# Edge weights multiplied into the dst one-hots on ScalarE, place one-hots in one comparison per batch, window sums and outputs later in the step

**Profile.** One profiled execution on the slowest core, in us unless ns is written; L12 is line 12 of the kernel. 1 busy time (PEld: TensorE's weight loads), 2 busy tenths in 40 slices (PEclk: granted clock), 3 DMA queues, 4 the chain that ended last, 5 costly groups with the idle time before them and its releaser, 6 DMA issues.

```text
span 2177.6 us, 50643 instructions
## 1 busy us (share of the span) xinstructions
PE 1771.1 (81%) x14437; PEld 1578.5 (72%) x14437; DVE 1766.9 (81%) x4539; ACT 1102.8 (51%) x2581; POOL 1676.5 (77%) x997
## 2 busy tenths in 40 slices
PE   2588888898888889888888888888888888889870
PEld 2477777787777778777777877777787777777860
DVE  5589888888787888879788887878788787888844
ACT  3365545555554555545454554545455454555520
POOL 3188888888887887878788787878878787888850
PEclk8799999999999999999999999999999999999975
DMA  8655555555555555555555555545545555555426
GB/s 240 192 94 90 81 82 88 78 82 89 82 84 81 83 79 83 81 79 90 79 79 85 77 81 79 90 78 80 85 76 86 80 83 79 89 74 84 54 25 238
DMA packets 302323, 198.01 MB, mean 91 GB/s; under 512 B 111012, under 2 KB 268981, under 8 KB 301480
## 3 DMA queue, kind: packets, MB, share of 16 engines
q0 software_dynamic: 139968, 63.11, 32.0%
q1 hardware_dynamic: 160396, 126.30, 21.0%
q10 hardware_dynamic: 1626, 4.59, 0.7%
HBM read 114.20 MB, written 80.31 MB: 89 GB/s over the span
## 4 chain that ended last, share of the span: by engine, by line
PE 66%; DVE 18%; issue 9%; DMA 1%; ACT 1%; SPq 1%; DVEq 1%
PE Mr_ps L1052 18%; PE Or_ps L1062 16%; PE R_ps L1029 10%; DVE area_x L824 9%; PE Ms_ps L994 9%; PE Ys_ps L1004 9%; PE TC_ps L1043 4%; DVE xb_sb L832 3%; DVE OH L810 1%; DVE xb_sb L955 1%; DVE rank L796 1%; PE TC_ps L1018 1%; DVE area_g L752 1%; DMA area_g<-table 1%; PE TC_ps L1016 1%
## 5 line engine op out<-in xcount | busy, mean ns | idle before, releaser
L651 POOL DMA_INDIRECT table<-area_g,index x972 | 1655.5, 1703 | 419.7 <-issue 231.4
L1052 PE MATMUL Mr_ps<-area_x 125*128 125x128 f32 x3136 | 471.2, 289 | 212.0 <-DVE area_x L824 207.3
L1052 PEld LDWEIGHTS Mr_ps<-area_x 125*128 125x128 f32 x3136 | 391.7, 193 | 308.2 <-DVE area_x L824 294.1
L832 DVE TENSOR_TENSOR xb_sb<-xb_sb,Or_ps 128x384 f32<-128x384 f32 (+1 forms) x480 | 281.8, 587 | 244.2 <-PE Or_ps L1062 243.9
L1062 PE MATMUL Or_ps<-G_r,area_x 128*128 128x128 f32 x3136 | 455.8, 285 | 9.6 <-DVE xb_sb L832 9.6
L824 DVE SCALAR_TENSOR_TENSOR area_x<-ramp,area_x 125x128 f32<-125x128 f32 x1568 | 451.5, 345 | 0.0
L1029 PE MATMUL R_ps<-OH,pay 128*101 128x512 bf16 (+1 forms) x1920 | 446.6, 342 | 3.2 <-DVE OH L810 2.4
L543 ACT COPY area_x<-Mr_ps 128x384 f32<-128x384 f32 (+1 forms) x480 | 243.4, 507 | 390.5 <-PE Mr_ps L1052 356.3
L1062 PEld LDWEIGHTS Or_ps<-G_r,area_x 128*128 128x128 f32 x3136 | 402.2, 197 | 11.2 <-issue 10.5
L810 DVE TENSOR_SCALAR OH<-wide,pos,valid 128x1226 bf16<-128x1226 f16 x640 | 386.5, 605 | 0.1
L994 PE MATMUL Ms_ps<-area_g,X_s 128*97 128x128 f32 x1944 | 282.3, 282 | 68.3 <-issue 63.5
(11 more groups left out here) (114 smaller groups left out, 1015.6 us busy)
## 6 DMA issues: line engine op xcount, KB each, us to landing
src_bc<-src_by_chunk_rows SPq DMA_DIRECT2D x162, 384.0 KB
ea_s<-in_edge_attr_dram SPq DMA_DIRECT2D x162, 96.0 KB
table<-area_g,index POOLq DMA_INDIRECT x972
ea_r<-in_edge_attr_dram SPq DMA_DIRECT2D x32, 320.0 KB
table<-zeros SPq DMA_DIRECT2D x3, 3136.0 KB, 15.3
G_s<-g_rows SPq DMA_DIRECT2D x162, 32.0 KB, 3.4
area_h<-table SPq DMA_DIRECT2D x7, 448.0 KB, 7.0
area_x<-table SPq DMA_DIRECT2D x7, 448.0 KB, 10.8
```

Source lines behind the costliest of these rows:

```text
L651: pool.indirect_dma_start(tables[r], bass.IndirectOffsetOnAxis(index[:, s, k:k + 1], 0), rows[:, s, k, 0:F], None, bounds_check=bound, oob ...
L832: dve.tensor_tensor(xb_sb[:, h0:h0 + k, :], xb_sb[:, h0:h0 + k, :], Or_ps[:, 0:k * P].rearrange("p (k c) -> p k c", c=P), ALU.add).then_in ...
L1052: last = pe.matmul(Mr_ps[:, i * P:(i + 1) * P], XT[0:SLOTS, (par + s) % 2, h0 + i - HIS[s], 0:P], LW[0:SLOTS, (par + 1 + j) % 2, i, :], st ...
```

**Starting point.**

- time before, median of 3 runs: 2182.36 us (2181.84 to 2183.59)
- the profiled execution: 2179.4 us, span 2177.6 us
- busy: TensorE: 1771.1 us, 81%
- busy: VectorE: 1766.9 us, 81%
- busy: GpSimd: 1676.5 us, 77%
- busy: ScalarE: 1102.8 us, 51%
- granted TensorE clock from 180 to 2080 us: 0.96 to 0.97
- stretch 640 to 1560 us: 920 us, 73 evictions of the slots, one per step

**Reference program.**

```python
h = jnp.maximum(_layernorm(x, axis=-1), 0.0)
msg_x = norm[:, None] * h[col]                                   # norm = edge_weight, col = dst
agg = jax.ops.segment_sum(msg_x, row, num_segments=N_NODES)      # row = src
agg_e = jax.ops.segment_sum(norm[:, None] * edge_attr, row, num_segments=N_NODES)
x = x + jnp.concatenate([agg, agg_e], axis=1) @ W + b
```

**Change tried.** ScalarE multiplies the edge weights into the dst one-hots in place, with one activation per block (`weigh`), where VectorE had multiplied them into the place one-hots with one instruction per block. VectorE makes the place one-hots of a batch in one comparison (`make_L`). The last sums of a step (j + 2) and the outputs that follow move into the next step, on all three engines. ScalarE's copies of Mr and Ms change their order. New semaphores D_set, weighed and L_set carry the order between the engines.

```diff
...
@@ -536,6 +538,15 @@
                     act.wait_ge(Mr_ready, n * NB + PER * (s - 1 if s >= 2 else s + STEPS - 1) - (NB if s < 2 else 0))
                 act.copy(XT[0:SLOTS, (par + s) % 2, 0:h, WIN_R:XW], TC_ps[0:SLOTS, 0:h * TC].rearrange("p (h c) -> p h c", c=TC)).then_inc(T_set, 1)
 
+            def weigh(n, par, j):
+                h0, k = HB[j]
+                s = j // PER
+                act.wait_ge(D_set, n * STEPS + s + 1)
+                for i in range(k):
+                    at = XT[0:SLOTS, (par + s) % 2, h0 + i - HIS[s], :]
+                    last = act.activation(at[:, 0:P], at[:, 0:P], ACT.Copy, scale=at[:, WIN_R + D:WIN_R + D + 1])
+                last.then_inc(weighed, 1)
+
             def copy_Mr(n, par, j):
                 k = HB[j][1]
                 act.wait_ge(Mr_ready, n * NB + j + 1)
@@ -550,17 +561,20 @@
                 routes = not (fixed and n == TURNS)
                 for s in range(STEPS):
                     j, t = PER * s, n * STEPS + s
-                    if s and two:
-                        copy_Mr(n, par, j - 1)
-                    elif before:
-                        copy_Mr(n - 1, 1 - par, NB - 1)
                     if scatters(n, s):
                         copy_Ms(n, s, 0)
                     if two:
                         copy_T(n, par, s)
                     if scatters(n, s):
                         copy_rows(n, s, 0)
+                    if s and two:
+                        copy_Mr(n, par, j - 1)
+                    elif before:
+                        copy_Mr(n - 1, 1 - par, NB - 1)
+                    if scatters(n, s):
                         copy_Ms(n, s, 1)
+                    if two:
+                        weigh(n, par, j)
                     if prep and s == 0:
                         pieces_1(n + 1, 1 - par)
                     if prep and s == 2:
@@ -570,11 +584,14 @@
                     if scatters(n, s):
                         copy_rows(n, s, 1)
                     if two:
+                        weigh(n, par, j + 1)
                         copy_Mr(n, par, j + 1)
                     if scatters(n, s + 1):
                         scale(t + 1, (s + 1) % STEPS, (par + s + 1) % 2)
                     if routes:
                         keep_slots(n, par, s)
+                    if two:
+                        weigh(n, par, j + 2)
 
             def drain():
                 copy_Mr(TURNS, TURNS % 2, NB - 1)
@@ -582,6 +599,7 @@
             def one(main):
                 def head():
                     act.sem_inc(T_set, STEPS)
+                    act.sem_inc(weighed, NB)
                     act.sem_inc(Mr_set, NB)
                     pieces_1(0, 0)
                     pieces_2(0, 0)
@@ -813,17 +831,15 @@
                 h, xs = HIS[s + 1] - HIS[s], (par + s) % 2
                 dve.wait_ge(T_set, n * STEPS + s + 1)
                 dve.tensor_tensor(XT[0:SLOTS, xs, 0:h, 0:WIN_R], ramp[0:SLOTS, 0:WIN_R].unsqueeze(1).to_broadcast([SLOTS, h, WIN_R]),
-                                  XT[0:SLOTS, xs, 0:h, WIN_R + V:WIN_R + V + 1].to_broadcast([SLOTS, h, WIN_R]), ALU.is_equal)
-
-            def make_LW(n, par, j):
+                                  XT[0:SLOTS, xs, 0:h, WIN_R + V:WIN_R + V + 1].to_broadcast([SLOTS, h, WIN_R]), ALU.is_equal).then_inc(D_set, 1)
+
+            def make_L(n, par, j):
                 h0, k = HB[j]
                 s = j // PER
+                at = h0 - HIS[s]
                 dve.wait_ge(Mr_ready, n * NB + j - 1)
-                for i in range(k):
-                    at = XT[0:SLOTS, (par + s) % 2, h0 + i - HIS[s], :]
-                    last = dve.scalar_tensor_tensor(LW[0:SLOTS, (par + 1 + j) % 2, i, :], ramp[0:SLOTS, :], at[:, XW - 1:XW],
-                                                    at[:, WIN_R + D:WIN_R + D + 1].to_broadcast([SLOTS, P]), ALU.is_equal, ALU.mult)
-                last.then_inc(LW_set, 1)
+                dve.tensor_tensor(L_r[0:SLOTS, (par + 1 + j) % 2, 0:k, :], ramp[0:SLOTS, :].unsqueeze(1).to_broadcast([SLOTS, k, P]),
+                                  XT[0:SLOTS, (par + s) % 2, at:at + k, XW - 1:XW].to_broadcast([SLOTS, k, P]), ALU.is_equal).then_inc(L_set, 1)
 
             def add_O(n, j):
                 h0, k = HB[j]
@@ -847,11 +863,11 @@
                         make_OH(n, par, k + 1)
                     if two:
                         make_D(n, par, s)
-                        make_LW(n, par, j)
+                        make_L(n, par, j)
                     if s and two:
-                        add_O(n, j - 1)
+                        add_O(n, j - 2)
                     elif before:
-                        add_O(n - 1, NB - 1)
+                        add_O(n - 1, NB - 2)
                     if routes:
                         make_OH(n, par, k + 2)
                     if prep and s == 0:
@@ -861,29 +877,33 @@
                         pieces_rest(n + 1, 1 - par)
                     if prep and s == 3:
                         pieces_3(n + 1, 1 - par)
+                    if s and two:
+                        add_O(n, j - 1)
+                    elif before:
+                        add_O(n - 1, NB - 1)
                     if two:
-                        make_LW(n, par, j + 1)
+                        make_L(n, par, j + 1)
                     if scatters(n, s + 1):
                         make_X(t + 1, n + (s == STEPS - 1), (s + 1) % STEPS, (par + s + 1) % 2)
                     if routes:
                         make_OH(n, par, k + 3)
                     if prep and s in (1, 2, 3):
                         pick(n + 1, s - 1)
-                    if two:
-                        add_O(n, j)
-                        make_LW(n, par, j + 2)
                     if scatters(n, s + 1):
                         make_S(t + 1, (s + 1) % STEPS, (par + s + 1) % 2)
+                    if two:
+                        make_L(n, par, j + 2)
                     if prep and s == STEPS - 1:
                         make_pos(n + 1, 1 - par)
                     if two:
-                        add_O(n, j + 1)
+                        add_O(n, j)
                     if routes and s < STEPS - 1:
                         make_OH(n, par, k + RC)
                     elif prep:
                         make_OH(n + 1, 1 - par, 0)
 
             def drain():
+                add_O(TURNS, NB - 2)
                 add_O(TURNS, NB - 1)
 
             def count_passes():
@@ -899,7 +919,8 @@
 
             def one(main):
                 def head():
-                    dve.sem_inc(LW_set, NB)
+                    dve.sem_inc(D_set, STEPS)
+                    dve.sem_inc(L_set, NB)
                     dve.sem_inc(O_added, NB)
                     places(0, 0, 1)
                     make_H(0)
@@ -1046,10 +1067,11 @@
             def window_sum(n, par, j):
                 h0, k = HB[j]
                 s = j // PER
-                pe.wait_ge(LW_set, n * NB + j + 1)
+                pe.wait_ge(weighed, n * NB + j + 1)
+                pe.wait_ge(L_set, n * NB + j + 1)
                 pe.wait_ge(Mr_set, n * NB + j)
                 for i in range(k):
-                    last = pe.matmul(Mr_ps[:, i * P:(i + 1) * P], XT[0:SLOTS, (par + s) % 2, h0 + i - HIS[s], 0:P], LW[0:SLOTS, (par + 1 + j) % 2, i, :], start=True, stop=True)
+                    last = pe.matmul(Mr_ps[:, i * P:(i + 1) * P], XT[0:SLOTS, (par + s) % 2, h0 + i - HIS[s], 0:P], L_r[0:SLOTS, (par + 1 + j) % 2, i, :], start=True, stop=True)
                 last.then_inc(Mr_ready, 1)
 
             def window_out(n, half, par, j):
@@ -1075,16 +1097,25 @@
                     if two:
                         back(n, par, s)
                     if s and two:
-                        window_out(n, half, par, j - 1)
+                        window_out(n, half, par, j - 2)
                     elif before:
-                        window_out(n - 1, None, 1 - par, NB - 1)
+                        window_out(n - 1, None, 1 - par, NB - 2)
                     if routes:
                         route(n, par, k)
                     if scatters(n, s):
                         messages(n, s, 0)
+                    if s and two:
+                        window_sum(n, par, j - 1)
+                    elif before:
+                        window_sum(n - 1, 1 - par, NB - 1)
+                    if scatters(n, s):
                         sum_same(n, par, s, 1)
                     if routes:
                         route(n, par, k + 1)
+                    if s and two:
+                        window_out(n, half, par, j - 1)
+                    elif before:
+                        window_out(n - 1, None, 1 - par, NB - 1)
                     if prep and s in (1, 2, 3):
                         count_before(n + 1, s - 1, n, s)
                     if two:
@@ -1098,11 +1129,10 @@
                         window_out(n, half, par, j)
                     if routes:
                         route(n, par, k + 3)
```

(15 more changed lines are left out.)

**Forecast.** The prediction took TensorE as the limit before, and a ScalarE-TensorE ring of 12.5 us per step after. Its terms summed as 2182 + 80 (ring) - 30 (irregular steps) = 2232 us, range 2150 to 2285 us, slower 0.72.

**Effect.** New time over old: 1.0396, so slower.

| | before | after |
|---|---|---|
| time, median | 2182.1 us | 2269.01 us |
| ratio | | 1.0396 (95% interval 1.0378 to 1.0414) |
| span of the profiled execution | 2177.6 us | 2267.9 us |
| busy: ScalarE | 1102.8 us | 1536.3 us |
| busy: VectorE | 1766.9 us | 1617.8 us |

A forecast was written before the change was run, and what follows sets the result against it.

The forecast's parts named there:

- a pause of 1.6 us per step for VectorE: TensorE's wait before a step's last three sums, for VectorE's weighted one-hots (0.88 us) and the output's addition; the change removes it.
- 1.2 us less of VectorE's work in each step: Busy time the change was to take off VectorE per step, about 1.2 us, with ten activations per step added to ScalarE.
- The weighing costs 1.29 us for four blocks and 0.99 us for three: ScalarE's activations multiplying in the edge weights, at 0.30 us each behind one another: 1.29 us for four, 0.99 us for three.
- The ring takes 12.5 us: Once-per-step loop through ScalarE's and TensorE's in-order work, all three weighings included: 12.3 us, 12.5 us with six handovers of 0.04 us.
- 0.5 us more per step, 80 us: The ring against a mid-turn step of about 12 us: about 0.5 us longer, 80 us over 160 steps.
- 30 us back from the turn's irregular steps: Part of each turn's irregular 3 us returns as VectorE has more slack: say 1 us in each of 31 turns.
- The way to the other side: Cheaper or overlapped weighing makes the ring shorter than GpSimd's six transfers, 12.0 us; time about 2120 us; faster 0.22.

**Why the prediction was right.**

The main cause of the measured 87 us is a ring of dependences that closes once per step through ScalarE's and TensorE's program order, and in which the weighing stands twice. ScalarE multiplies the weights into the dst one-hots of the first batch (the weighing) only behind the copy of Ms that TensorE's sums release, and the second only behind the copy of the rows that TensorE's messages release; TensorE waits for both weighings before it goes on. The ring takes 12.70 us; the step before had taken 11.80 to 11.92 us. It is shown by the kernel in which only the weighing of the second batch was moved ahead of the copies that wait for TensorE: with the same instructions it took 2133.3 us for 2269.0, and its usual step 11.53 us. Without the weighing, in the same order, the usual step was 11.26 us. What that is worth depends on GpSimd: leaving the weighing out gave back 72 us with all six transfers per step and 256 us with four (2265.6 to 2010.0 us).

Step by step:

- **TensorE bounds the kernel before, with a pause of 1.6 us per step for VectorE, which the new order ends: right.** TensorE's wait for the one-hots of Mr had been 207.3 us. With the new order of sums and outputs alone, and the weights still multiplied on VectorE, the kernel took 2164.4 us, 0.8% less than before, and this wait was down to 7.8 us in all. The usual step fell by 0.5 to 0.8 us, not by 1.6, to 11.26 and 11.04 us, and GpSimd's transfers stood next.
- **1.2 us less of VectorE's work in each step: right in kind, the size a little high, and it gained nothing.** VectorE's busy time fell by 149 us, 0.93 us per step, and its idle time grew; the comparison of the dst one-hots alone now waits 243.8 us for ScalarE.
- **The weighing costs 1.29 us for four blocks and 0.99 us for three: right.** It took 1.28 and 0.99 us. The Trainium skill's page "ScalarE: Activation LUTs" (What ACT_TABLE_LOAD costs) gives 186 ns and 0.833 ns per column for an ACTIVATE, 93 ns more for a pointer operand, and 93 ns of overlap between neighbours. By that one of 128 columns with a pointer scale is 386 ns, an estimate, and the trace has 395 ns.
- **The ring takes 12.5 us: it closes as forecast with two of the weighings, but one stretch of it was wrong, and it is 0.2 us short.** The measured loop is 12.70 us. From the scaling of the one-hots to the messages the forecast followed ScalarE, through the slots, the third weighing and the copy of Ms: 3.92 us, and 3.96 with a handover. In the trace this branch is done at 1022.86 us, 3.90 us behind the start of the scaling at 1018.96. TensorE's own way from the end of the scaling, through Ms, TC, Or and the routing product (2.7 us), is the longer branch: the messages start at 1023.27 us, 4.31 us behind the start of the scaling. So the third weighing isn't in the ring. That the total came so near is partly luck, as the wrong branch is only 0.35 us shorter than the right one.
- **0.5 us more per step, 80 us: too small a term; the steps gave 114 us.** The forecast set the ring against a mid-turn step of about 12 us. The steps that the ring really lengthens took 11.80 to 11.92 us before, and are 0.78 to 0.90 us longer; the last step of each turn went from 11.03 to 12.13 us. Over the run these four steps of each turn grew by 114 us.
- **30 us back from the turn's irregular steps: 13 us came from there.** The first step of a turn fell only from 13.48 to 13.13 us, and where the loop starts again from 19.4 to 18.7 us, 13 us over the run. Another 11.9 us came back where the forecast hadn't looked, behind ScalarE's last copy of the slots, so it is luck that 25 of the 30 us are there. The granted clock in the last 30 to 40 us there was 1.00 for 0.59 before. The weighing isn't needed for this: with the new order alone the clock was 1.00 there too (2072 to 2103 us), and a step took 8.2 us, for 8.6 in the kernel after and 13.8 before. What kept the clock up was not tried.
- **The way to the other side, a ring shorter than GpSimd's six transfers and a time of about 2120 us: the ring wasn't shorter, but the limit is real.** With the second weighing moved ahead the ring was shorter, and the kernel took 2133.3 us. With the weighing left out the step fell to 11.25 us, and yet the kernel took 2197.2 us, since the indirect transfers then were the chain. With two of six transfers left out as well it took 2010.0 us; the changed kernel with two of six left out took 2265.6 us and kept its steps of 12.70 us.

In sum: the forecast had 80 us for the ring and 30 us back, 50 us. Measured were 114 us in steps 1 to 4 of the turns, 13 us back in the first steps and 12 us at the end, about 89 us, near the 90 us between the two spans (2177.6 and 2267.9 us). So 34 us of the miss lie in the size of the ring's term, and 5 us in what came back.

The kernel with no weighing at all (2197.2 us) was 64 us slower than the one with the early weighing (2133.3 us). GpSimd hardly waited for work in either: from 600 to 1600 us it waited 2.7 and 8.2 us for VectorE's index, for 73.4 in the changed kernel. Its transfers took 1.79 us each in the one and 1.72 in the other, and 0.07 us for each of 972 is an estimate of 68 us, about the difference. Why they took longer stays open.

**What to carry to other kernels.**

Work that moves to an idle engine is not free because that engine is idle half of the time: look at what it stands behind in that engine's program order, and who waits for it. Write down the loop that both engines' orders and the semaphores close, take the longer branch wherever two run side by side, and compare it with the step of the same kind before, not with a mean. Then put the new work where its engine waits anyway; here one call moved ahead of two copies was worth 136 us. And know the next limit ahead: when the ring was gone, GpSimd took over, though it had been only 77% busy in the kernel before, as each of its transfers had a gap of 0.30 us ahead of it that the busy share leaves out.

**What the hardware showed that was not expected.**

GpSimd's indirect transfers, 128 rows each, took 1.55 us when undisturbed and over 3 us beside some of VectorE's instructions. In the kernel without weighing, GpSimd's timeline at the end of a turn:

```profile
1384.28 3.16 POOL L666 DMA_INDIRECT table<-area_g,index  x1 [0.30 <-issue]
1387.74 1.55 POOL L666 DMA_INDIRECT table<-area_g,index  x1 [0.30 <-issue]
```

and VectorE's there:

```profile
1384.60 0.95 DVE L767 TENSOR_TENSOR area_g<-src_bc,src_s 128x768 f32<-128x768 f32 x1
1385.46 0.55 DVE L838 TENSOR_TENSOR area_x<-ramp,area_x 125x384 f32<-125x384 f32 x1
1385.93 1.17 DVE L811 TENSOR_REDUCE rank<-picked 128x20 f32<-128x980 f32 x1
```

In the kernel after, from 180 us to 1975 us, the 442 transfers that overlap a comparison for the place one-hots took 1.90 us in the mean, the 384 others 1.57 us. The Trainium skill's page "GPSIMD Engine Reference" (8. Key points) says that GpSimd shares its SBUF interfaces with VectorE, with contention from instructions that have two SBUF inputs. The comparison has two, and the trace agrees with it.

The reduction (L811), which has one input, isn't what makes the long transfer long. In the kernel without weighing all 31 transfers beside this reduction end 1.50 to 1.51 us behind its start, whether they began 0.31 or 1.66 us ahead of it. In the kernel after, the transfer beside it usually begins 0.04 us ahead of it, ends at the same place, and so takes 1.55 us:

```profile
1042.83 1.55 POOL L669 DMA_INDIRECT table<-area_g,index  x1 [0.30 <-issue]
```

By these ends, what holds the long ones lies ahead of the reduction, where the two comparisons stand one right behind the other (L767 and L838). No run left one of them out.
